# Newton-Schulz square roots on eight cores: x read by rows and by columns, small operations with an operand in PSUM, new instruction orders

## The diff under test

- The host gives the kernel x twice, laid out by rows (x) and by columns (x_t), with the 16 matrices of a step beside each other in a partition. The transposed a of steps 1 to 7 is no longer made of squares: x_t is loaded into a_t, and ScalarE scales and centres it in place. In step 0 TensorE transposes the raw x, and ScalarE makes a_t from PSUM.
- VectorE makes a_n of all four batches of step 0 (two of them before), and ScalarE that of the others.
- TensorE transposes W in step 0 only (steps 0 and 1 before), and P2 in steps 0 and 7 (0, 1 and 7 before); P stays at steps 0 and 1.
- The polynomial's constants move: a shift of a (and of w) is added by GpSimd behind the product aa (ww) instead of before it, and the eviction of aa adds a_t times a constant instead of a multiple of the identity.
- Statistics take a pair of matrices with one instruction. The small operations keep some intermediate values twice, in SBUF and in PSUM. The scales of the output are made for two steps at once.
- z, q and t5 lie in other buffers (z_n, and q_n for q and t5; before, zq_n and p2_t), and banks are assigned by table.
- The orders of all engines and of the DMA queue are new and written out. TensorE runs 101 warming transposes of the identity in place of 34.

```diff
-        BY_PE = dict(a={0}, p={0, 1}, w={0, 1}, p2={0, 1, last})
+        BY_PE = dict(p={0, 1}, w={0}, p2={0, 7})
...
+        DVE_MAKES = ((0, 0), (0, 1), (0, 2), (0, 3),)
+
+        def an_done(s, b):
+            if (s, b) in DVE_MAKES:
+                return an_ready_dve, DVE_MAKES.index((s, b)) + 1
+            return an_ready, done(s, b) - sum(made < (s, b) for made in DVE_MAKES)
...
-            def load(s):
-                for b in range(BATCHES):
-                    sp.dma_start(x_sb[:, s % SLOTS, bs(b)], x_dram[s, :, bs(b)]).then_inc(x_loaded[s % SLOTS][b], 16)
...
+            def load(s, b):
+                if s >= SLOTS and b == 0:
+                    sp.wait_ge(out_stored[s % SLOTS], 16 * BATCHES * (s // SLOTS))
+                sp.dma_start(x_sb[:, s % SLOTS, bs(b)], x[s, :, bs(b)]).then_inc(x_loaded[s % SLOTS][b], 16)
+
+            def load_t(s, b):
+                if s >= 2:
+                    sp.wait_ge(y2_ps, done(s - 2, b))
+                sp.dma_start(a_t[s % 2][:, bs(b)], x_t[s, :, bs(b)]).then_inc(xt_loaded[s % 2][b], 16)
...
-            def move_a(s):
-                sp.wait_ge(a_blocks, blocks_of("a", s, BATCHES - 1))
-                if s >= 2:
-                    sp.wait_ge(y2t_ps, step_done(s - 2))
-                move_squares(blocks_a, a_t[s % 2], at_moved, OFF_DIAGONAL)
...
-            def a_plus_p1(s, b):
-                pool.wait_ge(*((at_ps, pe_transposes_of("a", s, b)) if by_pe("a", s) else (a_blocks, blocks_of("a", s, b))))
-                add_p1(a_n[s % 2], b).then_inc(a_p1_ready, 1)
...
+            def a_shift(s, b):
+                pool.wait_ge(aa_ps, done(s, b))
+                shift(a_n[s % 2], b, eye_shift).then_inc(a_shifted, 1)
...
+            def make_a_t(s, b):
+                act.wait_ge(*small_at(chain_of(s, b), BIAS_MADE))
+                if s == 0:
+                    act.wait_ge(xt_ps, done(0, b))
+                else:
+                    act.wait_ge(xt_loaded[s % 2][b], 16 * len(range(2 - s % 2, s + 1, 2)))
+                for i, m in enumerate(mm(b)):
+                    src = bank_of("xt", 0, b)[:, i] if s == 0 else a_t[s % 2][:, m]
+                    ins = nc.scalar.activation(a_t[s % 2][:, m], src, ACT.Identity,
+                                               scale=a_scale[:, s % 2, m:m + 1], bias=a_bias[:, s % 2, m:m + 1])
+                ins.then_inc(at_ready, 1)
...
             def statistics(s, g):
                 b = g * GROUP_MATS // BATCH_MATS
                 dve.wait_ge(x_loaded[s % SLOTS][b], 16 * (s // SLOTS + 1))
-                for m in range(g * GROUP_MATS, (g + 1) * GROUP_MATS):
-                    nc.vector.bn_stats(stats[:, s % 2, m], x_sb[:, s % SLOTS, m]).then_inc(chain_sem(chain_of(s, b), "stats_done"), 1)
-
-            def parts_of(c):
-                return stats[:, step_of(c) % 2].rearrange("p (g c) (r s) -> p g (c r) s", c=GROUP_MATS, s=3)[:, gs_of(c)]
+                pair = x_sb[:, s % SLOTS, g * GROUP_MATS:(g + 1) * GROUP_MATS]
+                nc.vector.bn_stats(stats[:, s % 2, g], pair.rearrange("p m j -> p j m")).then_inc(chain_sem(chain_of(s, b), "stats_done"), 1)
...
                 elif k == 2:
-                    for before in chains_before(c):
-                        dve.wait_ge(*small_at(before, BIAS_MADE))
-                    nc.vector.tensor_copy(mean[:, gs], mean_ps(c)).then_inc(small, 1)
+                    nc.vector.tensor_tensor(dev_ps, by_row[:, :, :, 1], spread(mean_ps_of(c), groups), ALU.subtract).then_inc(small, 1)
                 elif k == 3:
-                    dve.wait_ge(*small_at(c, 1))
-                    nc.vector.scalar_tensor_tensor(dev_sq[:, gs], dev[:, gs], float(N // 2), dev[:, gs], ALU.mult, ALU.mult).then_inc(small, 1)
+                    dve.wait_ge(*small_at(c, DEV_BESIDE))
+                    nc.vector.scalar_tensor_tensor(by_row[:, :, :, 0], dev_ps, float(N), dev[:, gs], ALU.mult, ALU.mult).then_inc(small, 1)
                 elif k == 4:
-                    dve.wait_ge(*small_at(c, 3))
-                    nc.vector.tensor_tensor(sq_part[:, gs], parts_of(c)[:, :, :, 2], dev_sq[:, gs], ALU.add).then_inc(small, 1)
+                    nc.vector.tensor_copy(mean[:, s % 2, gs], mean_ps_of(c)).then_inc(small, 1)
                 else:
-                    dve.wait_ge(*small_at(c, 4))
-                    nc.vector.tensor_reduce(sq_row[:, ms_of(c)], sq_part[:, gs].rearrange("p g (c r) -> p (g c) r", r=2),
-                                            AX_X, ALU.add).then_inc(chain_sem(c, "sq_summed"), 1)
+                    dve.wait_ge(*small_at(c, DEV_SQ_MADE))
+                    nc.vector.tensor_reduce(sq_row[:, gs], by_row[:, :, :, 0:3:2], AX_X, ALU.add).then_inc(small, 1)
+
...
                 if k == 0:
-                    dve.wait_ge(chain_sem(c, "sq_ps"), turn_of(c) + 1)
-                    for before in chains_before(c):
-                        dve.wait_ge(*small_out_at(before, RATIO_MADE))
-                    nc.vector.tensor_copy(sq[:, ms], sq_ps(c)).then_inc(small, 1)
-                elif k == 1:
                     dve.wait_ge(roots_out, c + 1)
                     nc.vector.reciprocal(root_inv[:, ms], root_0[:, ms]).then_inc(small, 1)
+                elif k == 1:
+                    nc.vector.reciprocal(root_ps, root_0[:, ms]).then_inc(small, 1)
                 elif k == 2:
-                    dve.wait_ge(*small_at(c, 6))
-                    nc.vector.scalar_tensor_tensor(root_half[:, ms], sq[:, ms], 0.5, root_inv[:, ms], ALU.mult, ALU.mult).then_inc(small, 1)
+                    nc.vector.tensor_copy(sq[:, s, ms], sq_ps_of(c)).then_inc(small, 1)
                 elif k == 3:
-                    dve.wait_ge(*small_at(c, 7))
-                    nc.vector.scalar_tensor_tensor(norm[:, ms], root_0[:, ms], 0.5, root_half[:, ms], ALU.mult, ALU.add).then_inc(small, 1)
+                    dve.wait_ge(*small_at(c, ROOT_BESIDE))
+                    nc.vector.scalar_tensor_tensor(root_h[:, ms], root_ps, -0.5, root_inv[:, ms], ALU.mult, ALU.mult).then_inc(small, 1)
                 elif k == 4:
-                    dve.wait_ge(*small_at(c, 8))
-                    nc.vector.reciprocal(a_scale[:, s % 2, ms], norm[:, ms]).then_inc(small, 1)
+                    dve.wait_ge(*small_at(c, HALF_MADE))
+                    nc.vector.tensor_tensor(root_u[:, ms], root_h[:, ms], sq_ps_of(c), ALU.mult).then_inc(small, 1)
                 elif k == 5:
-                    dve.wait_ge(*small_at(c, SCALE_MADE))
-                    nc.vector.scalar_tensor_tensor(of_mats(a_bias[:, s % 2, ms]), spread(mean[:, gs], groups), -1.0,
-                                                   of_mats(a_scale[:, s % 2, ms]), ALU.mult, ALU.mult).then_inc(small, 1)
...
-                small_out = chain_sem(c, "small_out")
+                    dve.wait_ge(*small_at(c, STEP_MADE))
+                    if s >= 2:
+                        dve.wait_ge(at_ready, step_done(s - 2))
+                        dve.wait_ge(*an_done(s - 2, BATCHES - 1))
+                    nc.vector.scalar_tensor_tensor(a_scale[:, s % 2, ms], root_u[:, ms], 1.5, root_ps, ALU.add, ALU.mult).then_inc(small, 1)
+                elif k == 6:
+                    nc.vector.scalar_tensor_tensor(scale_ps, root_u[:, ms], 1.5, root_ps, ALU.add, ALU.mult).then_inc(small, 1)
+                else:
+                    dve.wait_ge(*small_at(c, SCALE_BESIDE))
+                    nc.vector.scalar_tensor_tensor(of_mats(a_bias[:, s % 2, ms]), of_mats(scale_ps), -1.0, spread(mean[:, s % 2, gs], groups),
+                                                   ALU.mult, ALU.mult).then_inc(small, 1)
...
+            def p_from_banks(s, b):
+                dve.wait_ge(aa_ps, done(s, b))
+                if s >= 1:
+                    dve.wait_ge(pp1_ps, done(s - 1, b))
+                nc.vector.scalar_tensor_tensor(p_t[:, bs(b)], a_t[s % 2][:, bs(b)], P1, bank_of("aa", s, b)[:], ALU.mult, ALU.add).then_inc(pt_ready, 1)
...
-            def transpose_a(s, b):
-                before = by_squares_before("a", s)
-                if b == 0 and before:
-                    dve.wait_ge(a_copied, before * len(DIAGONAL))
-                    dve.wait_ge(at_moved, before * len(OFF_DIAGONAL) * MOVES)
-                dve.wait_ge(*a_done(s, b))
-                transpose_blocks(blocks_a, a_n[s % 2], b).then_inc(a_blocks, 1)
...
+            def xt(s, b):
+                into = claim("xt", s, b)
+                pe.wait_ge(x_loaded[0][b], 16)
+                transposes(into, b, lambda m: x_sb[:, 0, m], xt_ps)
...
-                if by_pe("a", s):
-                    pe.wait_ge(at_ready, pe_transposes_of("a", s, b))
-                elif b == 0:
-                    pe.wait_ge(a_copied, squares_of("a", s, len(DIAGONAL)))
-                    pe.wait_ge(at_moved, squares_of("a", s, len(OFF_DIAGONAL) * MOVES))
-                pe.wait_ge(a_p1_ready, done(s, b))
```

(324 more changed lines are left out.)

2081 lines of the change are left out of this document (1161 added, 920 removed), and 75 rows, old and new, of tables (W4_SCALE, order).

## The program it belongs to

```python
g = v.reshape(B_, G, C_ // G, H_, W_)              # 16 groups of 2 channels
g = (g - mean(g)) / sqrt(var(g) + 1e-5)            # A, 32 x 32 matrices of 128 x 128
normA = jnp.sqrt(jnp.sum(A2 * A2, axis=(1, 2)))
Y = A2 / normA[:, None, None]
Z = I
for _ in range(5):
    T = 0.5 * (3.0 * I - jnp.matmul(Z, Y))
    Y = jnp.matmul(Y, T)
    Z = jnp.matmul(T, Z)
return x + Y * jnp.sqrt(normA)[:, None, None]
```

## The kernel as it stood

| what | value |
|---|---|
| time, median of 3 (lowest to highest) | 339.87 us (339.31 to 340.27) |
| span of the profiled execution, slowest core | 357.4 us |
| spans of the 8 cores | 350.7 to 357.4 us |
| TensorE matmul busy | 346.1 us, 97%, 2770 instructions |
| VectorE busy | 258.8 us, 72%, 644 instructions |
| ScalarE busy | 207.0 us, 58%, 476 instructions |
| GpSimd busy | 171.0 us, 48%, 142 instructions |
| DMA | 34.95 MB, 46704 packets, of which 38080 under 2 KB |
| chain that ended last | TensorE 89% of it |

### Profiler output for the unedited kernel

The page is one execution under the profiler, slowest core; times in us unless marked ns, Lnnn a source line. Parts: engine busy times, 40 slices in busy tenths (PEclk is TensorE's granted clock), DMA queues, the critical chain, the costliest instruction groups (busy, mean ns, idle before and its releaser), DMA issues.

```text
span 357.4 us, 9450 instructions; the slowest of 8 cores (350.7 to 357.4 us)
## 1 busy us (share of the span) xinstructions
PE 346.1 (97%) x2770; PEld 342.1 (96%) x2770; DVE 258.8 (72%) x644; ACT 207.0 (58%) x476; POOL 171.0 (48%) x142
## 2 busy tenths in 40 slices
PE   6899999999899999999999999999999999999994
PEld 5789999999899999999999999999999999999994
DVE  5779898989978966798759967597678238413816
ACT  1234886859553794738764694659864540864050
POOL 0122540516873776643955558635965534713200
PEclk9559999999998888988889898898888988988999
DMA  6870021111347436633366414433272423130304
GB/s 165 227 198 1 3 54 37 46 47 32 78 116 215 108 88 184 170 97 76 75 185 173 103 48 130 122 95 83 65 189 60 104 56 106 50 87 16 106 0 117
DMA packets 46704, 34.95 MB, mean 98 GB/s; under 512 B 5312, under 2 KB 38080, under 8 KB 46656
## 3 DMA queue, kind: packets, MB, share of 16 engines
q1 hardware_dynamic: 46656, 34.36, 36.6%
HBM read 8.39 MB, written 8.39 MB: 47 GB/s over the span
## 4 chain that ended last, share of the span: by engine, by line
PE 89%; DVE 4%; issue 2%; DMA 2%; POOL 1%; ACT 1%; SPq 0%; DVEq 0%; ACTq 0%; POOLq 0%
PE bank L1344 84%; PE bank L1339 3%; DMA x_sb<-x 2%; DVE x_sb L935 1%; DVE p_t L906 1%; POOL a_n L412 1%; DVE p_n L913 1%; PE bank L1439 1%; SPq L332 0%; PE bank L1330 0%; ACT a_n L524 0%; DVE blocks_a L843 0%; DVE zq_n L923 0%; PE bank L1335 0%; DVE stats L737 0%
## 5 line engine op out<-in xcount | busy, mean ns | idle before, releaser
L425 POOL TENSOR_TENSOR p_n<-blocks_p,eye_pd 32x512 f32<-32x512 f32 x44 | 55.7, 1267 | 46.2 <-DVE blocks_p L843 41.1
L412 POOL TENSOR_TENSOR a_n<-a_n,eye_p 128x512 f32<-128x512 f32 x32 | 40.2, 1272 | 58.9 <-DVE blocks_a L843 36.8
L1344 PE MATMUL bank<-p_n,p_t 128*128 128x128 f32 x512 | 67.2, 292 | 0.1
L1344 PEld LDWEIGHTS bank<-p_n,p_t 128*128 128x128 f32 x512 | 64.8, 208 | 0.5 <-issue 0.4
L412 POOL TENSOR_TENSOR w_n<-w_n,eye_p 128x512 f32<-128x512 f32 x32 | 40.0, 1275 | 35.3 <-PE bank L1339 21.0
L524 ACT ACTIVATE a_n<-x_sb,a_bias,a_scale 128x128 f32<-128x128 f32 x120 | 48.2, 489 | 6.7 <-DVE a_bias L795 6.6
L445 POOL TENSOR_TENSOR x_sb<-x_sb,y_t 128x512 f32<-128x512 f32 x28 | 34.8, 1273 | 20.4 <-ACT y_t L565 20.2
L928 DVE SCALAR_TENSOR_TENSOR p_t<-bank,eye 128x512 f32<-128x512 f32 x32 | 22.0, 690 | 30.0 <-PE bank L1344 29.9
L553 ACT ACTIVATE v_t<-bank 128x512 f32<-128x512 f32 x32 | 19.1, 597 | 37.4 <-PE bank L1344 37.2
L541 ACT ACTIVATE y_t<-bank 128x512 f32<-128x512 f32 x32 | 19.0, 595 | 34.8 <-PE bank L1344 34.2
L906 DVE TENSOR_TENSOR p_t<-bank,eye_pt 128x512 f32<-128x512 f32 x32 | 21.6, 681 | 22.4 <-PE bank L1344 22.3
(11 more groups left out here) (74 smaller groups left out, 600.1 us busy)
## 6 DMA issues: line engine op xcount, KB each, us to landing
x_sb<-x SPq DMA_DIRECT2D x32, 256.0 KB, 5.8
out<-x_sb SPq DMA_DIRECT2D x32, 256.0 KB, 2.9
p_n<-blocks_p SPq DMA_DIRECT2D x112, 64.0 KB, 2.0
a_t<-blocks_a SPq DMA_DIRECT2D x84, 64.0 KB, 2.0
w_t<-blocks_w SPq DMA_DIRECT2D x72, 64.0 KB, 2.0
```

What stands on the lines that cost most here:

```text
L412: return nc.gpsimd.tensor_tensor(tile[:, bs(b)], tile[:, bs(b)], on_batch(eye_p1), ALU.add)
L425: return nc.gpsimd.tensor_tensor(dst[rows, i], blocks_p[rows, i], eyes, ALU.add)
L1344: ins = nc.tensor.matmul(into[:, i], lhs_t(m), rhs(m), start=True, stop=True)
```

## Timing with the edit

The edit saved 0.93% of the run time.

| | kernel before | changed kernel |
|---|---|---|
| median time, us (15 runs each) | 339.06 | 335.72 |
| ratio to before, 95% interval | | 0.9907 [0.9887, 0.9928] |
| the same, a second time, beside later runs | 339.87 | 336.10, 0.9888 [0.9858, 0.9917] |
| span of the profile, slowest core, us | 357.4, and 337.7 in a second profile | 334.3 |

The change gains 0.9 to 1.1%, 3.3 to 3.8 us, where 7.5 were forecast. The profile of before that stands ahead of the prediction was taken while the chip held the clock back (from 107 us on its records fall to 0.8125 again and again); such executions (343 to 388 us, among them five of the nine with x in runs of 512 bytes) count in no ratio, and a second profile of the kernel before, with mean clocks of 0.983 to 0.999, is the one to compare with.

The account below looks back on a forecast made before the run. TensorE was taken to bound the kernel almost everywhere; removed work 3.5, start 3.5 and holes 1.5, less 1 at the end, gave 7.5 us gained, so 332.4 us, between 326 and 338.5 us.

Parts of the forecast that it names:

- 32 transposes less: Step 1: eight batches of four transposes (W and P2) go, at 0.44 us a batch: 3.5 us off the path.
- start, up to 60 us: Low clock from 8 to 24 us: earlier transposes of raw x, GpSimd behind aa, more warming; 3.5 us gained.
- holes after it, 60 to 300 us: Around 90 us: 0.8 us there and about as much behind it, as VectorE loses transposes of a; 1.5 us back.
- end, before the last product: Last batch: w4, t5 and y5 follow each other with nothing between, about 1 us lost.
- The longer list of VectorE: At the start: a longer DVE list stands against the gain, beside ScalarE's making of a_t; no size of its own.
- The mid part's clock: From 140 to 180 us: TensorE busy all 40 us at granted clock 0.88; the change takes no products away there.
- The way to the slower side: Steps 2 to 6: ScalarE's added work and the shared DMA queue open 3 us holes; 347 us; slower 0.11.

## Afterwards

### Why the prediction was wrong in size

The main cause of the measured gain is that TensorE has 32 transposes less (those of W and P2 in step 1). With 32 transposes of the identity put back into the same step and nothing else touched, the kernel took 338.28 us, 0.9997 [0.9968, 1.0026] of the kernel before, where the change as it is takes 0.9907 [0.9887, 0.9928]. That is 0.9%, 3.0 us (or 3.7 us against the change's second measurement, 0.9888), for 3.5 forecast from four transposes taking 0.44 us. The rest of the change gains about as much in the middle and behind the last product as it loses at the start and before the last product, which is why the 32 transposes come out as the whole. The change lowered the time, and 335.72 us lies inside the range of 326 to 338.5; the gain was put at 7.5 us and is 3.3.

Term by term, in us, with the removed transposes at their nominal time and the rest by medians over the cores of the traces (the start from the instructions left at 60 us, so the holes count from there):

```
                                     forecast      measured
32 transposes less                   -3.5          -3.5 nominal (-3.0 to -3.7 by the runs)
start, up to 60 us                   -3.5          +2.4 (0.9 to 2.7)
holes after it, 60 to 300 us         -1.5          -2.2 to -2.7
end, before the last product         +1.0          +2.1
end, behind the last product         not named     -1.0
sum                                  -7.5          -2.2 to -2.7
```

The timed gain is 3.3 to 3.8 us. The time is that of the slowest core, and medians of terms need not add up to it: the slowest core's span fell by 3.2 to 3.4 us (337.7 to 334.3 and 334.5) and the mean of the eight by 2.8 and 3.6.

**The start was the step that failed.** It was forecast to give 3.5 us, because transposes of a and GpSimd's addition left the path and 67 more warming transposes (they are 59) would bring the clock up. The premises are right: the chain ahead of the first product no longer has GpSimd's 1.27 us, both its factors are ready at 15.4 us on the slowest core, and in two profiles every core is at full clock for good from 5.4 to 16.5 us on, where the kernel before gets there at 7.4 to 23.6 us. But the warming transposes stand in TensorE's queue in front of the products. On the slowest core 32 of them took 4.34 us and held the first product until 17.96 us, 2.6 us after its factors (0.5 to 3.0 us over the cores of two profiles), and 38 more, together with the transposes of P and the product pp1 of batch 0, fill the 6.7 us to the same product of the next batch. With 42 in place of 101, TensorE was 20 instructions (2.2 us) further at 60 us, or 6 (0.7 us) against the second profile of the changed kernel. The time, 0.9886 [0.9849, 0.9922], isn't separable from the changed kernel's; four cores dropped to half clock once more, which may be why. Warming was counted as filling idle time, and it was partly work on the path.

The longer list of VectorE was named as a risk and given no price. It holds the second batch too: VectorE evicts the first product before it makes the scale of the second batch, so the second batch's factors are ready only 0.55 us before its product, and with the 38 transposes gone the product still comes 5.7 us behind the first, where the kernel before has 4.0. No run put VectorE's old order back.

The third thing missed is the first DMA: the statistics of the first batch start at a median of 6.2 us in place of 4.2, since x comes in runs of 2 KB. With x in runs of 512 bytes again they start at 4.2 us, but no gain is shown (0.9913 [0.9868, 0.9958]): the factors of the first product are there 1.3 us earlier, and the product, behind 32 warming transposes, starts at 14.9 us for 15.2 in the changed kernel run beside it. How the 2.4 us divide between TensorE's queue, VectorE's order and the late landing isn't settled.

**The holes gave more than was forecast.** One hole near 90 us and its like were seen (1.5 us). The profile of before had its clock held back, so TensorE was too slow to show the others. At full clock the kernel before waits 7.3 us between 40 and 300 us (median core), up to 3.4 us of it for DMA moves of P's squares. The changed kernel waits 3.9 to 4.4 (0.7 us of the difference lies before 60 us). Giving the kernel before the new layout alone took its holes to 6.3, and the waits for P's squares, 1.0 to 3.4 us a core, to 0.2 to 1.7; giving the changed kernel x in runs of 512 bytes brought 1.6 us of holes back (5.5 for 3.9). So a third to a half of this gain is the layout's; the parts of the rest weren't run singly.

**The mid part's clock was misread.** A granted clock of 0.88 from 140 to 180 us was taken for a property of the kernel. It was one of that execution: a second profile shows 1.00 there, 347 instructions for 323. It named TensorE as the bound, which stands, but it hid the idle time. The Trainium skill, "TensorE: Matmul & The Clock Gate", Part 1, tells of a limiter that takes a die to 13/16 of the clock, and advises budgeting 1.95 GHz for sustained dense matmuls on all cores. The first profile's 0.8125 is that ratio, and one set of runs (366 to 369 us) shows it from 60 to 115 us on; but in the timed runs near 336 and 339 us all eight cores, with TensorE busy 95% in the profiles, keep a mean of 0.967 or more. The measurement decides: the times compared here are those at 2.4 GHz.

**The end was mis-sized.** The idle time before the last product was put at 1 us, for the one wait of y5 on t5. It is 2.1, as the last batch's q and v are waited for too. With the last 14 batches in another order the holes fell to 0.5 us and the time to 0.9844 [0.9813, 0.9875] of before, 1.5 to 2.1 us less. Behind the last product 1.0 us came back that wasn't forecast (5.2 to 4.2 us). The kernel before with the new layout alone has 4.7, so about half is the larger runs of the stores; the rest was only read from the trace: VectorE has one batch's outputs left there and not four in a row.

**The way to the slower side did not come.** ScalarE's work from 140 to 180 us rose from 29.3 to 34.5 us, by 5.2, as forecast (5), and no hole of 3 us per step opened: from 140 to 180 us TensorE is busy 39.8 us. The loads of x by columns share the DMA queue with the squares without harm of that size.

### What to carry to other kernels

Where TensorE is the bound, work taken off it is worth its own time and can be forecast to within half a microsecond; what is forecast for a start or an end needs the order of each engine's queue read, not only which waits vanish. Warming instructions on TensorE are free only as long as the data they wait for isn't there: compare the time at which the factors are ready with the time at which the product starts, and then ask whether the factors themselves wait for an earlier product. Before a profile carries a sum, set its span beside the timed runs: 357.4 against 339.9 us said that it wasn't the execution to reason from, and its clock and idle times were both wrong for the case.

### What the runs showed of the hardware that was not expected

- Larger DMA runs landed later at the start. With eight cores loading at once, the first 256 KB of x were there for the first statistics at 3.8 to 5.2 us in runs of 512 bytes and, over all profiles, at 4.8 to 7.4 us in runs of 2 KB; both the kernel before and the changed one were run either way. Why isn't shown.
- The same kernel, instruction for instruction, shows starts that differ by 4.6 us between cores of one execution: in the second profile of the changed kernel the first product starts at 13.3 us on the core whose clock was full from 5.5 us on, and at 17.9 us on one that was at half clock (1.2 GHz) from 8.4 to 15.2 us. The time is that of the slowest core, so a gain of the median core needn't show in it.
